# One-hots interleaved by pairs of tiles in the count, ranking and slab stages of a graph network kernel

**Profile.** One profiled execution on the slowest core, in us unless ns is written; L12 is line 12 of the kernel. 1 busy time (PEld: TensorE's weight loads), 2 busy tenths in 40 slices (PEclk: granted clock), 3 DMA queues, 4 the chain that ended last, 5 costly groups with the idle time before them and its releaser, 6 DMA issues. The chain is left out here.

```text
span 7948.8 us, 124234 instructions
## 1 busy us (share of the span) xinstructions
PE 4702.6 (59%) x28437; PEld 3515.5 (44%) x28438; DVE 4461.4 (56%) x14642; ACT 1261.5 (16%) x4005; POOL 4309.1 (54%) x3463
## 2 busy tenths in 40 slices
PE   6589888888888888860038665532222222209696
PEld 5344455555555555540038555432222222208585
DVE  7878666666666666659532667754444444431313
ACT  0023333333333333330000000000000000000101
POOL 0046667666666667660220678777777777740000
PEclk5578867777776777665569555555555555559898
DMA  0001221211221221136527333332222222219191
GB/s 20 1 11 35 59 38 39 59 38 39 57 40 38 39 58 39 37 74 236 162 112 301 70 81 79 83 73 61 61 61 61 57 62 62 57 22 364 43 372 41
DMA packets 612266, 644.26 MB, mean 81 GB/s; under 512 B 396280, under 2 KB 549008, under 8 KB 576519
## 3 DMA queue, kind: packets, MB, share of 16 engines
q1 hardware_dynamic: 471760, 500.71, 20.1%
q0 software_dynamic: 134272, 89.36, 7.5%
q10 hardware_dynamic: 6118, 53.08, 2.0%
HBM read 425.43 MB, written 213.96 MB: 80 GB/s over the span
## 5 line engine op out<-in xcount | busy, mean ns | idle before, releaser
L374 POOL DMA_INDIRECT sorted_rows<-rows,place_i x1600 | 2093.9, 1309 | 1180.0 <-issue 608.7
L1294 POOL DMA_INDIRECT gathered_rows<-feature_table,gather_index x1600 | 2008.1, 1255 | 518.1 <-issue 473.6
L1372 PE MATMUL block_total<-attr_half,block_hot 125*128 125x65 f32 x4192 | 955.9, 421 | 1554.3 <-DMA attr_half<-in_edge_attr_dram 1544.5
L1372 PEld LDWEIGHTS block_total<-attr_half,block_hot 125*128 125x128 f32 x4192 | 912.7, 331 | 1598.4 <-issue 1391.9
L538 PE MATMUL part<-high,low 125*128 x3612 | 1405.3, 528 | 109.6 <-DVE high L414 103.3
L414 DVE TENSOR_TENSOR high<-iota_g,window_keys 125x1568 f16 x903 | 875.2, 969 | 7.4
L1330 DVE TENSOR_SCALAR block_hot<-iota_f,block_keys 125x128 f32<-125x128 f32 x2096 | 604.3, 352 | 425.2 <-PE block_total L1372 264.8
L526 PE MATMUL count_rows<-counts,lo_rows_f 128*125 128x49 f32 x3200 | 761.4, 328 | 0.0
L538 PEld LDWEIGHTS part<-high,low 125*128 x3612 | 436.8, 121 | 683.6 <-issue 613.6
L395 DVE CUSTOM_DVE_ANT_0 picked<-count_rows,oh_hi 125x49 bf16<-125x49 f32 x1600 | 314.0, 235 | 740.8 <-PE count_rows L527 647.7
L526 PEld LDWEIGHTS count_rows<-counts,lo_rows_f 128*125 128x125 f32 x3200 | 673.5, 260 | 92.4 <-issue 87.3
(11 more groups left out here) (343 smaller groups left out, 5496.3 us busy)
## 6 DMA issues: line engine op xcount, KB each, us to landing
piece_round<-slabs SPq DMA_DIRECT2D x140, 1120.0 KB, 7.2
slabs<-slab SPq DMA_DIRECT2D x20, 3920.0 KB, 19.7
piece_conv<-slabs SPq DMA_DIRECT2D x70, 1120.0 KB, 5.2
attr_half<-in_edge_attr_dram SPq DMA_DIRECT2D x262, 250.0 KB
scanned<-scan_out ACTq DMA_DIRECT2D x10, 4480.0 KB
scanned<-message_sums SPq DMA_DIRECT2D x50, 896.0 KB
sorted_rows<-rows,place_i POOLq DMA_INDIRECT x1600
gathered_rows<-feature_table,gather_index POOLq DMA_INDIRECT x1600
```

The lines of the kernel that those rows point to most:

```text
L374: pool.indirect_dma_start(sorted_rows[:, :], bass.IndirectOffsetOnAxis(ap=place_i[:, h, u:u + 1], axis=0), rows[:, h, u, :], None).then_in ...
L1294: pool.indirect_dma_start(got[b][:, j, :], None, table[:, :], bass.IndirectOffsetOnAxis(ap=index[b][:, j:j + 1], axis=0)).then_inc(gathere ...
L1372: nc.tensor.matmul(total[b][:, :], hot[:, j, :], attr[j // HALF][:, j % HALF, :], start=False, stop=True, skip_group_check=True).then_inc( ...
```

**Starting point.**

- three runs: 7977.16, 7926.72, 7940.66 us; median 7940.66
- the profiled execution: its span is 7948.8 us, between the runs shown
- count stage: 61 to 275 us
- ranking with slabs: 363 to 3530 us
- all later layers: 3530 to 7949 us, not touched

**Reference program.**

```
h = relu(layernorm(x)); x = x + L0(h)   # sum, max, mean of edge_attr_32 over each SOURCE node
h = relu(layernorm(x)); x = x + L1(h)   # degree-normalised sum over edges: x[src] into dst
h = relu(layernorm(x)); x = x + L2(h)   # w * x[dst] summed into src
h = relu(layernorm(x)); x = x + L3(h)   # two gated rounds with edge_attr_64
```

**Change tried.** The interleave is by 2 tiles everywhere instead of by 8 and by 4. A batch of 8 one-hots is now 4 blocks of 2 tiles: element a of tile u is at block u // 2, place a * 2 + u % 2. The matmuls then step 4 bytes from element to element. DVE still makes the block with one instruction of the same number of elements, of which the counting numbers are read again for each block and the two keys of a block again for each element. The tables of counting numbers shrink with it (`iota_rg` of 128 x 8 becomes `iota_2` of 128 x 2, `iota_g` of 392 x 4 becomes 392 x 2). The instructions of each engine, their order and their waits stay as they were.

```
 def one_hots(nc, g, out_lo, out_hi, n):
     def keys(x, width):
-        return x[:, bass.ds(n * RG, RG)].unsqueeze(1).broadcast_to([EP, width, RG])
-    nc.vector.tensor_tensor(out_lo, g["iota_rg"][0:EP, :, :], keys(g["lo"], P), ALU.is_equal)
-    return nc.vector.tensor_tensor(out_hi, g["iota_rg"][0:EP, 0:HI, :], keys(g["hi"], HI), ALU.is_equal)
+        return x[:, bass.ds(n * RG, RG)].rearrange("p (q b) -> p q b", b=2).unsqueeze(2).broadcast_to(
+            [EP, RG // 2, width, 2])
+    def iota(width):
+        return g["iota_2"][0:EP, 0:width, :].unsqueeze(1).broadcast_to([EP, RG // 2, width, 2])
+    nc.vector.tensor_tensor(out_lo, iota(P), keys(g["lo"], P), ALU.is_equal)
+    return nc.vector.tensor_tensor(out_hi, iota(HI), keys(g["hi"], HI), ALU.is_equal)
...
-        oh_lo = s.sb("hist_lo", [EP, 2, P, RG], BF16)
-        oh_hi = s.sb("hist_hi", [EP, 2, HI, RG], BF16)
+        oh_lo = s.sb("hist_lo", [EP, 2, RG // 2, P, 2], BF16)
+        oh_hi = s.sb("hist_hi", [EP, 2, RG // 2, HI, 2], BF16)
...
-                        last = nc.tensor.matmul(hist[:, :], oh_lo[:, h, :, u], oh_hi[:, h, :, u], start=False,
+                        last = nc.tensor.matmul(hist[:, :], oh_lo[:, h, u // 2, :, u % 2], oh_hi[:, h, u // 2, :, u % 2], start=False,
...
-        iota_g = s.sb("iota_g", [P, KEYW, WGRP], FP16)
+        iota_g = s.sb("iota_g", [P, KEYW, 2], FP16)
...
+            def by_pairs(x):
+                return x.rearrange("p (q a b) -> p q a b", q=WGRP // 2, b=2)
+            def iota_pairs(width):
+                return iota_g[0:EP, 0:width, :].unsqueeze(1).broadcast_to([EP, WGRP // 2, width, 2])
+            def pair_keys(x, width):
+                return x.rearrange("p (q b) -> p q b", b=2).unsqueeze(2).broadcast_to([EP, WGRP // 2, width, 2])
...
                     nc.vector.tensor_tensor(
-                        high[:, bass.ds(slot * (WGRP * KEYW), WGRP * KEYW)].rearrange("p (a b) -> p a b", b=WGRP),
-                        iota_g[0:EP, :, :], keys.unsqueeze(1).broadcast_to([EP, KEYW, WGRP]), ALU.is_equal
-                    ).then_inc(made, 1)
+                        by_pairs(high[:, bass.ds(slot * (WGRP * KEYW), WGRP * KEYW)]), iota_pairs(KEYW),
+                        pair_keys(keys, KEYW), ALU.is_equal).then_inc(made, 1)
...
-                nc.tensor.matmul(running[:, :], oh_lo[:, h, :, u], oh_hi[:, h, :, u], start=False, stop=True,
+                nc.tensor.matmul(running[:, :], oh_lo[:, h, u // 2, :, u % 2], oh_hi[:, h, u // 2, :, u % 2], start=False, stop=True,
...
                     for k in range(WGRP):
-                        last = nc.tensor.matmul(out, low[:, bass.DynSlice(slot * (P * WGRP) + k, P, WGRP)],
-                                                high[:, bass.DynSlice(slot * (WGRP * KEYW) + k, KEYW, WGRP)],
+                        q, b = divmod(k, 2)
+                        last = nc.tensor.matmul(out, low[:, bass.DynSlice(slot * (P * WGRP) + q * 2 * P + b, P, 2)],
+                                                high[:, bass.DynSlice(slot * (WGRP * KEYW) + q * 2 * KEYW + b, KEYW, 2)],
```

More of the change, by code:

```diff
@@ L194, in _ @@
             step(nc.vector.memset(g["hi"][:, NT:NT + RG], 0.0))
-            step(nc.vector.tensor_copy(g["iota_rg"][:, :, :], g["iota"][:, 0:P].unsqueeze(2).broadcast_to([P, P, RG])))
+            step(nc.vector.tensor_copy(g["iota_2"][:, :, :], g["iota"][:, 0:P].unsqueeze(2).broadcast_to([P, P, 2])))
             dve.wait_ge(tiles_float, 4)
@@ L293, in rank_and_build @@
     with Scope(nc) as s:
-        oh_lo = s.sb("oh_lo", [EP, 2, P, RG], BF16)
-        oh_hi = s.sb("oh_hi", [EP, 2, HI, RG], BF16)
+        oh_lo = s.sb("oh_lo", [EP, 2, RG // 2, P, 2], BF16)
+        oh_hi = s.sb("oh_hi", [EP, 2, RG // 2, HI, 2], BF16)
         lo_rows_b = s.sb("lo_rows_b", [P, 2, 2, QUAD, EP], BF16)
@@ L395, in pick @@
                 nc.vector.tensor_tensor_reduce(out=picked[:, h, u, :], in0=count_rows[u // 2 % 2][:, u % 2, :],
-                                               in1=oh_hi[:, h, :, u], scale=1.0, scalar=0.0, op0=ALU.mult,
+                                               in1=oh_hi[:, h, u // 2, :, u % 2], scale=1.0, scalar=0.0, op0=ALU.mult,
                                                op1=ALU.add, accum_out=place[:, h, u:u + 1]).then_inc(placed, 1)
+            def by_pairs(x):
[4 more added lines that the diff above has]
+                return x.rearrange("p (q b) -> p q b", b=2).unsqueeze(2).broadcast_to([EP, WGRP // 2, width, 2])
             def window(i, j, before, offset):
@@ L409, in window @@
                     nc.vector.tensor_tensor(
-                        low[:, bass.ds(slot * (P * WGRP), P * WGRP)].rearrange("p (a b) -> p a b", b=WGRP),
-                        iota_g[0:EP, 0:P, :],
-                        g["lo_tiles"][:, bass.ds(t, WGRP)].unsqueeze(1).broadcast_to([EP, P, WGRP]), ALU.is_equal)
+                        by_pairs(low[:, bass.ds(slot * (P * WGRP), P * WGRP)]), iota_pairs(P),
+                        pair_keys(g["lo_tiles"][:, bass.ds(t, WGRP)], P), ALU.is_equal)
                     dve.wait_ge(keys_ready, v + 1)
                     nc.vector.tensor_tensor(
-                        high[:, bass.ds(slot * (WGRP * KEYW), WGRP * KEYW)].rearrange("p (a b) -> p a b", b=WGRP),
-                        iota_g[0:EP, :, :], keys.unsqueeze(1).broadcast_to([EP, KEYW, WGRP]), ALU.is_equal
-                    ).then_inc(made, 1)
-            nc.vector.tensor_scalar(iota_g[:, :, :], g["iota"][:, 0:KEYW].unsqueeze(2).broadcast_to([P, KEYW, WGRP]),
+                        by_pairs(high[:, bass.ds(slot * (WGRP * KEYW), WGRP * KEYW)]), iota_pairs(KEYW),
+                        pair_keys(keys, KEYW), ALU.is_equal).then_inc(made, 1)
+            nc.vector.tensor_scalar(iota_g[:, :, :], g["iota"][:, 0:KEYW].unsqueeze(2).broadcast_to([P, KEYW, 2]),
                                     KEY_SCALE, None, ALU.mult).then_inc(iota_ready, 1)
@@ L503, in turn @@
                         last = nc.tensor.transpose(turned[:, q, u, 0:EP],
-                                                   oh_lo[:, h, :, q * QUAD + u], g["identb"][0:EP, 0:EP])
+                                                   oh_lo[:, h, (q * QUAD + u) // 2, :, u % 2], g["identb"][0:EP, 0:EP])
                 last.then_inc(turned_ready, 1)
@@ L526, in chain @@
                 nc.tensor.matmul(out, lo_rows_f[:, h, q, v, :], counts[:, u % 2, :], start=True, stop=False)
-                nc.tensor.matmul(out, earlier[:, h, q, v, :], oh_hi[:, h, :, u], start=False,
+                nc.tensor.matmul(out, earlier[:, h, q, v, :], oh_hi[:, h, u // 2, :, u % 2], start=False,
                                  stop=True).then_inc(count_rows_ready, 1)
@@ L1094, in kept_to_rank @@
                             ("sdw", [EP, NT, 3], F32), ("lo", [EP, NT + RG], FP16), ("hi", [EP, NT + RG], FP16),
[L1095 removed]
+                            ("iota_2", [P, P, 2], FP16)):
         g[name] = ctx.enter_context(nc.sbuf_tensor(name, shape, dt))
```

**Forecast.** The prediction took PE to bound the ranking, with POOL close behind; savings of 25 (count stage), 314 (rounds 11 to 98) and 40 us (rounds 0 to 10), 379 in all, gave 7570 us, range 7450 to 7800.

**Outcome.** New time over old: 0.9738, so faster.

The changed kernel takes 7742.43 us (median; 7732.0 to 7749.3), the kernel before 7941.34 us beside it (7926.72 to 7977.16): ratio 0.9738, 95% interval 0.9715 to 0.9762, 199 us faster. That is inside the range and 172 us above the forecast; it lies beyond the forecast's own 7450 to 7650, in the part that the range takes from rival 3.

A forecast was written before the change was run, and what follows sets the result against it.

The forecast's parts named there:

- rival 3: Ranking: the matmul price falls but the clock stays as it was; 250 us saved, 7690 us; chance 0.15.
- The price on PE: Window matmuls at 4-byte instead of 8-byte step: 174 ns for 348 at 2.4 GHz, 327 for 350 at 1.2 GHz.
- Rival 2: Column distance is not what holds PE in window matmuls; no change, 7925 to 7950 us; chance 0.1.
- The step: A ranking step at 2.4 GHz goes from 2.57 to 2.03 us, about 0.5 saved; a round of 8 saves about 4.
- The clock: Ranking: matmuls closer together are granted more of the high level, so the granted clock rises above 0.73.
- POOL late next: Ranking: after the change POOL, at 25.7 us a round, becomes the bound of most rounds.
- POOL's floor: Rounds 11 to 98: 2678 us less floor 2256 and 108 idle at slab stores, 314 us saved (at most 422).
- PE as the bound before: Ranking before the change: PE is the one waited for, DVE 648 us for it; POOL stands close behind.
- The count stage: At most DVE's wait for PE goes, 0.25 us in each of 100 rounds: 25 us saved (0 to 28).
- Rounds 0 to 10: Early ranking rounds: PE's part falls below DVE's 320 us; 417 us become 375, 40 saved (0 to 97).
- DVE at no cost: DVE's one-hots in count stage and ranking last as before with runs of two; cost taken as nothing.
- rival 1: DVE pays 0.522 ns more per element for runs of two in the one-hots; 8350 us, slower; chance 0.1.

The follow-up runs named there:

- e8: The changed kernel with all one-hots tile by tile (interleave of 1), so PE reads contiguous columns; ratio 1.0626 to the kernel before, 8355 us.
- e3: The changed kernel with POOL's 8 indirect scatters per half replaced by one plain transfer; ratio 0.9495 to the kernel before.
- e7: The kernel before the change with POOL's 8 scatters per half replaced by one plain transfer; ratio 0.9843.
- the second pair: The kernel before and the changed kernel profiled again in later sessions, without edit; ratio 0.9708.
- e1: The kernel before with only the slab windows (`low`, `high`, `iota_g`) interleaved by pairs, the one-hots still by eight; ratio 0.9815.
- e2: The kernel before with only the one-hots of count and ranking by pairs, the slab windows still by four; ratio 0.9916.
- e4: The changed kernel with SP loading the next half's `attr` before it waits for the slab store; ratio 0.9604 to the kernel before.
- e10: The kernel before the change, profiled again without edit on the chip of the experiments; 7858 us in its profile, ratio 1.
- e9: The changed kernel run again without edit on the chip of the experiments; ratio 0.9708 to the kernel before, 7642 us.
- e12: The changed kernel with `attr` loaded ahead of the slab store and `low`'s keys at even places through two shifted tables; ratio 0.9570, 7528 us.

**Why the prediction was right, and where its size was off.**

**The range** holds the result, but only by the width that rival 3 lent it; the direction and the order of the bounds were foreseen, the size was not.

**The price on PE** was right: 174 and 327 ns forecast, 174 and 327 measured. Rival 2 is out. The rule of the Trainium skill ("Advanced Engine Details and Errata", section "Memory Cachelines"), by which two hits in 16 bytes suffice, does not describe these reads: 8 bytes of step cost 348 ns at 2.4 GHz, 4 bytes 174, contiguous columns 166 (e8).

**The step** at the full clock comes out as forecast, 2.01 us for 2.03, where nothing else is in the way, but a round does not have eight of them. In the changed kernel the steps of places 3, 6 and 7 with one group at the full clock have a median of 2.18 us where the keys of this group and the next are even and of 2.58 where both are odd; before they took 2.57 to 2.58 either way. Without scatters (e3) it is 2.04 and 2.43: the forecast's step is the one with even keys and no scatters. By place (e7 to e3) six steps saved 0.24 to 0.37 us, one 0.63, and the last, with the loop's turn, took 0.18 longer. DVE's one-hots, the compare and the loop's turn do not get shorter, and `low` with odd keys got 0.135 us longer.

**The clock** rose as expected (0.73 to 0.77, and 0.77 to 0.80 in the second pair). What raised it is not shown: with the windows alone by pairs (e1) it is 0.77, as before the change, with the one-hots alone (e2) 0.79.

**POOL late next** was right: its waits for `place_i` fell from 389.5 to 145.2 us in the ranking, and e4 shows it nearly without remainder. **The step that failed** is the size of its floor: "POOL's floor is 1832 + 1411 x 0.30 = 2256 us", with the scatters of before, and 108 us of idle time at the stores. In the 87 rounds the scatters of before take 1810 us (e10):

```profile
L374 POOL DMA_INDIRECT sorted_rows<-rows,place_i x1393 | 1809.8, 1299 | 745.9 <-issue 404.7 <-DVE place_i L443 186.0 <-ACT rows L482 155.2
```

So the forecast makes 1810 + 418 + 102 = 2330 us there. Measured in the first profile: 1886.8 busy, 415.3 between scatters and 185.0 of waits, 2487 us; in e9 1883.3, 411.7 and 113.9, 2409 us. So the scatters took 73 to 77 us more. The idle time behind ACT's `rows` was nearly as kept (103.8 and 82.4), but POOL also waited 81 and 31 us for `place_i`, which the sum had at nothing: PE's rounds had not become short enough to stay ahead of it all the time. In the first profile 2487 - 2330 = 157 us are missing in these rounds, and 77 + 81 = 158 are these two.

**PE as the bound before** was too simple: by e7 the scatters already cost 1.6% there. A stage that two engines hold in turn gives less for a faster one of them than the distance between their floors.

**The count stage** gave 37 us for 25, above the bound of 28. The bound counted one wait of 0.28 us; but a round of 2.12 us fell to DVE's own 2 x 0.875 = 1.75, so 0.37 could go: a wait also takes away the 0.08 us by which DVE's instructions overlap. **Rounds 0 to 10** gave 32 for 40.

**DVE at no cost** was right for `high` (969 ns), `oh_lo` and `oh_hi`, so rival 1 is out. The section of the Trainium skill that it draws on ("Vector Engine (DVE) Microarchitecture Reference", section 5.1) found the mode for two elements per partition, not for many rows of two; the latter these runs show. The cost was wrong for `low` at odd tiles: 135 ns x 455 = 61 us of DVE, and e12 puts what reaches the end of all the odd keys, with `attr` ahead, at some 25 us.

**Rival 3** has the nearer number, 7690, and a part of the mechanism. Without scatters (e3) the rounds without a store do follow the clock: the third at the lowest clock takes 25.7 us at 0.76, the highest 24.1 at 0.91. With them that is 28.7 and 27.2 (POOL's rounds in the first profile, at 0.69 and 0.88), and nothing in e9 (26.8 and 26.9, at 0.73 and 0.90) or in e4: there POOL sets the rate.

**What to carry to other kernels.**

Let an operand that one engine writes and another reads be interleaved just so far that both keep their rate; here pairs of 2-byte elements did, and 4, 8 and 1 did not. When a change lifts one bound, size the next one with durations from the state that the change leads to, and count what delays it from elsewhere: moving one load ahead of a blocking store gave 90 us more, for a handful of lines. A computed address costs issue time too (0.13 us here); put it into a table.

**What the runs showed of the hardware.**

**Odd keys.** A row of two or four 2-byte keys that starts at an odd element costs DVE more: 692 - 425 = 267 ns for 256 rows of two, 557 - 425 = 132 for 128 rows of four, 1.03 to 1.04 ns a row. Two pages of the Trainium skill differ on this: "VectorE: DVE Perf Modes", section "Mode 2×_1P", asks for a 4-byte aligned start, "Vector Engine (DVE) Microarchitecture Reference", section 5.1, finds that alignment makes no difference. Here, with short rows that are read again and again, it does: with odd pairs `low` is as slow as e8's (691 ns), where the row is one element.

**POOL and DVE stand in each other's way.** A scatter takes 1.19 us in most cases (median 1191 ns of 1600) but up to 2.65. Timelines of POOL and of DVE in the changed kernel, around one short and one long one:

```profile
919.66 1.19 POOL L378 DMA_INDIRECT sorted_rows<-rows,place_i  x1 [0.30 <-issue]
921.15 1.70 POOL L378 DMA_INDIRECT sorted_rows<-rows,place_i  x1 [0.30 <-issue]
```
```profile
920.82 0.97 DVE L426 TENSOR_TENSOR high<-iota_g,window_keys 125x1568 f16 x1
```

The long one starts inside `high`, 0.64 us before its end, and lasts 0.51 longer. Over all scatters of this kernel those that start while `high` runs last 1605 ns on average (508), those that start beside the mask (`earlier`) or a pick 1189 (244). That is why the mean scatter grew: before the change 425 start inside `high` and last 1493 ns, and what all that start inside `high`, `low` or `oh_lo` take above 1.19 us grows from 203 to 297 us, while the whole grows by 89. With compares twice as long (e8) the mean is 1726. It goes the other way too: `window_keys` lasts up to 667 ns with scatters and never over 232 without (e3). The Trainium skill ("GPSIMD Engine Reference", section 1) has POOL share its SBUF interface with VectorE, in contention with instructions of two SBUF inputs; the compares are such, the mask reads PSUM, and the trace agrees.

**Open.** In the first profile of the changed kernel 8 half rounds away from any store take 18 to 21 us (11 to 16 are usual); in e9 there are two of 18, in the kernel before two of 17. They account for 25 of the 50 us by which POOL waited longer for `place_i` there than in e9 (81 against 31). In one of them (2069.6 to 2089.5 us) ACT starts its copy of `running` at 2078.83 though PE's matmul ended at 2075.84 and ACT had been idle for 5.8 us; the trace names no releaser, and the clock falls to 0.59 meanwhile. What holds ACT there was not tried.
